# Two of four squares moved behind a norm copy and four exponentials in ScalarE's queue

## The chip, the cores and the metric

The kernel runs on all eight cores of one Trainium2 chip (cores 0 to 3 are one die, cores 4 to 7 the other). Each core works on its own 2048 of the 16384 rows; there is no traffic between cores. The metric is the device time in microseconds (us) of the slowest core, so the other seven count only in that none may be slower.

## What is computed

The reference is one layer: random-feature attention with a residual and a layer norm, then a gated feed-forward block with a residual and a layer norm. Only the first half matters here.

```python
def _rfs(xw, ab, AB, gs):
    dot_products = jnp.einsum('...d,rd->...r', xw, ab[:, None] * gs)
    correction = (0.5 * jnp.sum(xw * xw, axis=-1))[..., None] * (ab * ab)
    return 1.0 / math.sqrt(NUM_RFS) * AB * jnp.exp(dot_products - correction)
weights = _rfs(input_weights, ab, AB, proj_matrix)
feats = _rfs(x, ab, AB, proj_matrix)
return jnp.einsum('bsr,or->bso', feats, weights)
...
x = _layernorm(x + attn(x)); x = _layernorm(x + ffn(x))
```

The same map `_rfs` is applied to the rows `x` and to the output weights `input_weights` (1024 x 1024). It needs for each row half the sum of its squares (the "norm"), a product with the projection, and an exponential.

## The kernel before

The program writes out one queue of instructions for each engine by hand; the order of the calls in the source is the order in each queue. An instruction waits for tokens (semaphore counts) of others.

The feature stage works on four tiles of 512 rows (`xf`, transposed). A unit `feat_unit(t, g)` multiplies tile t with four of the eight chunks of the projection: eight steps dk of four matmuls (L321), into four PSUM banks (banks 0 to 3 and 4 to 7 in turn). `feat_evict` empties the four banks: for each, VectorE forms `arg` = norm times xi plus product (L311), and ScalarE takes the exponential into `fe` (L313). `arg` has two buffers, so the third `arg` waits for the first exponential. The norm of a tile comes from squares on VectorE (`norm_x`), summed over partitions by two matmuls with a matrix of -0.5 (L288, L290), which `norm_x_mm` puts before the seventh of the eight steps, and a copy of the result from PSUM to `sbc` on ScalarE (L293). All `arg` instructions of the tile wait for that copy. For tile 3 the two matmuls go to bank 7.

The output weights `iw` come next. Their squares, `sqw`, are made on ScalarE in four quarters by `norm_w(0)` to `norm_w(3)` (L299, 128 x 2048 each). `w_unit(n)` multiplies them with the projection: eight steps of four matmuls (L366), into four banks of its own. The first, `w_unit(0)`, uses banks 4 to 7, and its fourth matmul opens bank 7. In its middle, behind sixteen matmuls, `norm_w_mm` puts the norm product of the weights: sixteen matmuls (L399) into banks 2 and 3, two for each eighth of `sqw`, so that the third quarter is read from the ninth matmul on and the fourth from the thirteenth on. ScalarE copies the result to `swbc` (L406); `w_evict` empties the banks as `feat_evict` does, with 1024 columns at a time. SyncE's first four loads of `xtok` wait for the last matmul of L399.

After the feature stage come the attention product (L484) with the first layer norm, the gate and up products (L597) and the down product (L886), which together take up the time from about 110 us to the end.

The place of the change in the source before is L424 to L444: the two feature units of tile 2, `norm_w(0)` to `norm_w(3)`, the first unit of tile 3, and the loop over `w_unit`.

Of the kernel before, what the change touches and what calls it, by code (L numbers as in the profile page):

```python
# [86 lines left out]
def build_nc():  # L87
# [57 lines left out]
    def bank(b, n=1):  # L145
        return P[:, b * 512:(b + n) * 512]
# [114 lines left out]
    def load_xt(i):  # L261
        s = i % 4
        first = (ld_iw[3], sw_mm[0]) if i < 4 else ()
        ld_xt[i] = p.dma("sync", f"ld_xt{s}", xtok[:, s * 1024:(s + 1) * 1024],
                         xtok_h[i * 128:(i + 1) * 128, :], *first, z1_read.get(i - 4))
# [20 lines left out]
    def norm_x_mm(t, b):  # L286
        o = (t % 2) * 4096
        p.run("tensor", lambda e: e.matmul(bank(b), mhalf[:, :], sqx[:, o:o + 512], start=True, stop=False),  # L288
              t_sq[t], t_half, freed[b])
        sq_read[t] = p.mark("tensor", lambda e: e.matmul(  # L290
            bank(b), mhalf[:, :], sqx[:, o + 512:o + 1024], start=False, stop=True))
        c = (t % 2) * 512
        s_ready[t] = p.mark("scalar", lambda e: e.activation(  # L293
            sbc[:, c:c + 512], bank(b), AF.Copy), sq_read[t], sbc_used.get(t - 2))
        freed[b] = s_ready[t]

    def norm_w(k):
        a, b = k * 2048, (k + 1) * 2048
        t_sq["w", k] = p.mark("scalar", lambda e: e.activation(sqw[:, a:b], iw[:, a:b], AF.Square), ld_iw[k])  # L299
# [7 lines left out]
    def evict_exp(ps, sb, t_s, rc, width, out, t_mm):  # L307
        s = arg_n[0] % 2
        arg_n[0] += 1
        a = arg[:, s * 1024:s * 1024 + width]  # L310
        t_arg = p.mark("vector", lambda e: e.scalar_tensor_tensor(  # L311
            a, sb, xisc[:, rc:rc + 1], ps, OP.mult, OP.add), t_mm, t_s, t_xis, arg_used.get(s))
        t_out = p.mark("scalar", lambda e: e.activation(  # L313
            out, a, AF.Exp, bias=biasx[:, rc:rc + 1], scale=xisc[:, rc:rc + 1]), t_arg, t_bias)
        arg_used[s] = t_out
        return t_arg, t_out
# [20 lines left out]
    def feat_part(t, rcs, banks, mid=None, at=6):  # L337
        toks = {}
        for dk in range(DK):
            if dk == at and mid is not None:  # L340
                mid((banks[0] + 7) % 8)
            if t == 0 and rcs[0] == 0:
                idle(IDLE.get(dk, 0))
            for rc, b in zip(rcs, banks):
                toks[rc] = feat_mm(rc, dk, t, b)
        return t, rcs, banks, toks

    def feat_unit(t, g, mid=None):
        b0 = 4 * (unit[0] % 2)
        unit[0] += 1  # L350
        return feat_part(t, range(4 * g, 4 * g + 4), range(b0, b0 + 4), mid)

    def feat_evict(t, rcs, banks, toks):
        for rc, b in zip(rcs, banks):
            o = (t % 2) * 512
            freed[b], t_exp[t, rc] = evict_exp(
                bank(b), sbc[:, o:o + 512], s_ready[t], rc, 512,
                fe[:, t * 4096 + rc * 512:t * 4096 + (rc + 1) * 512], toks[rc])
            sbc_used[t] = freed[b]
# [13 lines left out]
    def w_unit(n, mid=None):  # L373
        b0 = 4 * (unit[0] % 2)
        unit[0] += 1
        toks = {}
        for dk in range(DK):
            if dk == 4 and mid is not None:
                mid((b0 + 4) % 8 + 2)
            for j in range(2):  # L380
                for oh in range(2):
                    toks[j] = w_mm(2 * n + j, dk, oh, b0 + 2 * j + oh)
        return b0, toks
# [3 lines left out]
    def w_evict(n, b0, toks):  # L387
        for j in range(2):
            rc = 2 * n + j
            t_arg, t_wexp[rc] = evict_exp(bank(b0 + 2 * j, 2), swbc[:, :], sw_ready[0], rc, 1024,  # L390
                                          wt[:, rc * 1024:(rc + 1) * 1024], toks[j])
            freed[b0 + 2 * j] = freed[b0 + 2 * j + 1] = t_arg
# [38 lines left out]
    norm_w(1)  # L431
    u = feat_unit(2, 1)
    feat_evict(*u)
    norm_w(2)
    norm_w(3)

    u = feat_unit(3, 0, mid=lambda b: norm_x_mm(3, b))
    feat_evict(*u)
    for n in range(4):
        u = w_unit(n, mid=norm_w_mm if n == 0 else None)  # L440
        if n == 0:
            for i in range(4):
                load_xt(i)
        w_evict(n, *u)  # L444
# [510 lines left out]
def _get_nc():  # L955
    global _NC_CACHE
    if _NC_CACHE is None:
        _NC_CACHE = build_nc()
    return _NC_CACHE
# [45 lines left out]
```

How the kernel before makes its waits and increments, by code:

```python
    def wait(self, eng, *tokens):  # L57
        for tok in tokens:
            if tok is None:
                continue
            name, val = tok
            if self.waited.get((eng, name), 0) >= val:
                continue
            self.waited[eng, name] = val
            self.q[eng].append(lambda e, h=self.sem[name], v=val: e.wait_ge(h, v))
# [5 lines left out]
    def mark(self, eng, fn, *tokens, by=1, name=None):  # L71
        self.wait(eng, *tokens)
        name = name or "s_" + eng
        h = self.counter(name)
        self.count[name] += by
        self.q[eng].append(lambda e: fn(e).then_inc(h, by))
        return name, self.count[name]
```

## Time and profile before

| | us |
|---|---|
| median of three runs | 609.4 (609.28 to 609.42) |
| the profiled execution, its own time | 610.9 |
| its span, slowest core (core 6) | 609.3 |
| its span, fastest core (core 2) | 605.9 |
| TensorE busy in the span | 590.8 (97%) |
| VectorE busy | 421.9 (69%) |
| GpSimd busy | 381.9 (63%) |
| ScalarE busy | 202.2 (33%) |

The span runs from the first to the last instruction of a core; the profiled execution's own time holds some 1.6 us more. The page is that of core 6; the rows of the other cores come from the same execution. Start times are counted from each core's own first instruction. Matmuls follow each other every 0.216 us at the full clock while each is shown with 0.38 us, since they overlap in the array.

### The profile page before, as it was taken

How to read it: one execution, taken by the hardware profiler on the slowest of the kernel's cores; microseconds unless marked ns; L12 is line 12 of the kernel's file. 1: busy time of each engine (PE TensorE's matmuls, PEld its weight loads, DVE VectorE, ACT ScalarE, POOL GpSimd, SP SyncE). 2: the span in 40 equal slices, each digit the busy share in tenths (PEclk: the TensorE clock that was granted, in tenths of full speed). 3: DMA queues.
4: the chain of work that ended last, by engine and by line, in shares of the span. 5: the costliest groups of instructions: out<-in, count | busy, mean ns of one | idle time of the engine just before them, and what ended most of it. 6: DMA issues, size and time to landing. Idle time of an engine off the chain costs nothing.

```text
span 609.3 us, 9120 instructions; the slowest of 8 cores (605.9 to 609.3 us)
## 1 busy us (share of the span) xinstructions
PE 590.8 (97%) x2649; PEld 266.1 (44%) x2703; DVE 421.9 (69%) x689; ACT 202.2 (33%) x375; POOL 381.9 (63%) x341
## 2 busy tenths in 40 slices
PE   5999999999999999999999999999999999999995
PEld 1444444444444444444444444444444444444442
DVE  2468323477788777777777777777777678876775
ACT  1234834447853322332232223222320015300243
POOL 9100899400093288999999999999516495604950
PEclk7988999999999999999999999999999999999999
DMA  8999471599930110422422413324424749983433
GB/s 143 155 169 235 154 234 34 169 279 324 232 85 2 69 40 32 164 93 73 165 86 80 165 47 118 116 84 158 146 104 126 254 147 306 318 266 136 175 138 140
DMA packets 45106, 90.79 MB, mean 149 GB/s; under 512 B 19328, under 2 KB 26496, under 8 KB 41728
## 3 DMA queue, kind: packets, MB, share of 16 engines
q1 hardware_dynamic: 36752, 59.52, 31.0%
q0 software_dynamic: 8160, 30.41, 19.3%
q8 instruction: 23, 0.38, 0.3%
q14 instruction: 27, 0.22, 0.1%
q10 hardware_dynamic: 144, 0.26, 0.1%
HBM read 60.82 MB, written 23.59 MB: 139 GB/s over the span
## 4 chain that ended last, share of the span: by engine, by line
PE 94%; DMA 3%; issue 1%; DVE 1%; POOL 0%; ACT 0%; DVEq 0%; ACTq 0%; POOLq 0%
PE P L597 47%; PE P L886 24%; PE P L321 9%; PE P L484 9%; PE P L366 5%; DMA proj<-projT 3%; PE P L399 1%; POOL xf L80 0%; POOL proj L80 0%; PE P L288 0%; PE P L290 0%; ACT junk L781 0%; DVE zh L829 0%; DVE wbuf L652 0%; DVE ebuf L616 0%
## 5 line engine op out<-in xcount | busy, mean ns | idle before, releaser
L597 PE MATMUL P<-x1t,ring 128*128 128x512 bf16 x753 | 180.1, 379 | 1.2 <-DVE ebuf L616 0.4
L210 POOL TENSOR_TENSOR ring<-ring 128x512 bf16<-128x512 bf16 x120 | 135.3, 1160 | 13.1 <-DMA ring<-wgu 9.6
L597 PE MATMUL P<-xsum,ring 128*128 128x512 bf16 x564 | 138.7, 379 | 0.6
L597 PEld LDWEIGHTS P<-x1t,ring 128*128 128x128 bf16 x768 | 75.0, 98 | 91.5 <-issue 1.6
L210 POOL TENSOR_TENSOR stage<-stage 128x512 bf16<-128x512 bf16 x60 | 68.1, 1170 | 46.1 <-DMA stage<-wd 44.2
L597 PEld LDWEIGHTS P<-xsum,ring 128*128 128x128 bf16 x576 | 56.4, 98 | 68.0 <-issue 0.4
L886 PE MATMUL P<-tbuf,hact 128*128 128x512 bf16 x376 | 83.3, 379 | 0.4
L321 PE MATMUL P<-xf,proj 128*128 128x512 bf16 x250 | 63.3, 413 | 6.0 <-ACT lnst L180 5.5
L886 PE MATMUL P<-tbuf,sbuf 128*128 128x512 bf16 x282 | 62.5, 379 | 0.3
L612 ACT ACTIVATE ebuf<-P 128x512 f32<-128x512 f32 x48 | 28.2, 588 | 101.4 <-PE P L597 101.4
L632 ACT ACTIVATE hact<-P 128x512 bf16<-128x512 f32 x48 | 28.5, 597 | 91.7 <-PE P L597 68.2
L886 PEld LDWEIGHTS P<-tbuf,hact 128*128 128x128 bf16 x384 | 37.6, 98 | 45.3
L484 PE MATMUL P<-wt,fe 128*128 128x512 bf16 x251 | 55.2, 379 | 0.3
L616 DVE SCALAR_TENSOR_TENSOR ebuf<-P,ebuf 128x512 f32<-128x512 f32 x48 | 32.9, 686 | 29.9 <-ACT ebuf L612 29.6
L656 POOL TENSOR_TENSOR hact<-wbuf,hact 128x512 bf16<-128x512 f32 x24 | 27.9, 1161 | 40.8 <-DVE wbuf L653 40.4
L321 PEld LDWEIGHTS P<-xf,proj 128*128 128x128 bf16 x256 | 26.5, 104 | 42.1 <-issue 26.7
L886 PEld LDWEIGHTS P<-tbuf,sbuf 128*128 128x128 bf16 x288 | 28.2, 98 | 34.0
L210 POOL TENSOR_TENSOR xsum<-x1t 128x1024 bf16<-128x1024 bf16 x4 | 8.9, 2238 | 53.1 <-DVE lnst L469 53.1
L311 DVE SCALAR_TENSOR_TENSOR arg<-sbc,xisc_sb,P 128x512 f32<-128x512 f32 x32 | 22.9, 746 | 25.4 <-ACT sbc L293 13.2
L484 PEld LDWEIGHTS P<-wt,fe 128*128 128x128 bf16 x256 | 25.0, 98 | 30.2
L620 DVE SCALAR_TENSOR_TENSOR wbuf<-P,ebuf 128x512 f32<-128x512 f32 x48 | 33.2, 692 | 6.6 <-PE P L597 3.6
L618 DVE SCALAR_TENSOR_TENSOR ebuf<-P,ebuf 128x512 f32<-128x512 f32 x48 | 33.2, 692 | 5.0
(94 smaller groups left out, 683.9 us busy)
## 6 DMA issues: line engine op xcount, KB each, us to landing
tbuf<-t_hbm SPq DMA_DIRECT2D x14, 1536.0 KB, 8.6
ring<-wgu POOLq DMA_DIRECT2D x12, 1024.0 KB, 5.3
xtok_sb<-xtok SPq DMA_DIRECT2D x16, 512.0 KB, 5.5
t_hbm<-stage SPq DMA_DIRECT2D x8, 896.0 KB, 4.4
stage<-wd POOLq DMA_DIRECT2D x12, 512.0 KB, 3.6
x_hbm<-x1k SPq DMA_DIRECT2D x16, 256.0 KB, 3.8
xres<-x_hbm SPq DMA_DIRECT2D x16, 256.0 KB, 6.5
out<-zd SPq DMA_DIRECT2D x8, 512.0 KB, 6.2
```

The costliest lines, as they stand in the source:

```text
L210: out[o] = (p.mark(eng, lambda e: e.tensor_tensor(d, a, b, op), *toks, *behind),)
L321: fn = lambda e: e.matmul(bank(b), lhsT, rhs, start=(dk == 0), stop=(dk == DK - 1))
L366: fn = lambda e: e.matmul(bank(b), lhsT, rhs, start=(dk == 0), stop=(dk == DK - 1))
L484: fn = lambda e: e.matmul(bank(b), lhsT, rhs, start=(rc == 0), stop=(rc == RC - 1))
L597: fn = lambda e, dk=dk, lhsT=lhsT, rhs=rhs: e.matmul(bank(b), lhsT, rhs, start=(start and dk == 0), stop=(stop and dk == 3), skip_group_ch ...
L612: c4 = p.mark("scalar", lambda e: e.activation(eb, bank(bB), AF.Copy, scale=sc), t4, eb_free.get(par))
L616: e1 = p.mark("vector", lambda e: e.scalar_tensor_tensor(eb, bank(bC), -sc, eb, OP.mult, OP.add), t5, c4)
L618: e2 = p.mark("vector", lambda e: e.scalar_tensor_tensor(eb, bank(bA), sc, eb, OP.mult, OP.add), t1, e1)
L620: w1 = p.mark("vector", lambda e: e.scalar_tensor_tensor(wb, bank(bZ), sc, eb, OP.mult, OP.add), t6, e2, wb_free.get(par), st_stage[3])
L632: return p.mark("scalar", lambda e: e.activation(h[i, j], src, AF.Silu, scale=1.0 / 127.0), *tokens)
L656: wb_free[par] = p.mark("gpsimd", lambda e: e.tensor_tensor(h[1, 1], wb, h[1, 1], OP.mult), w3, sg)
L886: fn = lambda e, lhsT=lhsT, rhs=rhs, s=s, b=b: e.matmul(bank(b), lhsT, rhs, start=(s == 0), stop=(s == HP - 1))
```

## The change

`norm_w(2)` now stands behind the call of the first unit of tile 3 (and so behind the norm copy that this call puts into ScalarE's queue), and `norm_w(3)` behind that unit's evictions. No other line changes.

```diff
     u = feat_unit(2, 1)
     feat_evict(*u)
+
+    u = feat_unit(3, 0, mid=lambda b: norm_x_mm(3, b))
     norm_w(2)
+    feat_evict(*u)
     norm_w(3)
-
-    u = feat_unit(3, 0, mid=lambda b: norm_x_mm(3, b))
-    feat_evict(*u)
     for n in range(4):
```

ScalarE's queue from the second quarter's square to the copy of the weights' norm, as a difference (+ is now, - was before; names as above; `P` is PSUM):

```order
 L299 ACTIVATE sqw<-iw 128x2048 [waits ld_iw1]
 L313 ACTIVATE fe<-arg,biasx,xisc_sb 128x512 [waits s_vector] x4
+L293 ACTIVATE sbc<-P 128x512 [waits s_tensor]
 L299 ACTIVATE sqw<-iw 128x2048 [waits ld_iw2]
+L313 ACTIVATE fe<-arg,biasx,xisc_sb 128x512 [waits s_vector] x4
 L299 ACTIVATE sqw<-iw 128x2048 [waits ld_iw3]
-L293 ACTIVATE sbc<-P 128x512 [waits s_tensor]
-L313 ACTIVATE fe<-arg,biasx,xisc_sb 128x512 [waits s_vector] x4
 L406 ACTIVATE swbc<-P 128x1024 [waits s_tensor]
```

The copy `sbc` moved ahead of the third square, and the four exponentials moved ahead of the fourth.

TensorE's queue in the norm product of the weights (L399), the same matmuls in the same order:

```order
 L399 MATMUL P<-sqw,mhalf 128x512 [waits s_vector] x2
-L399 MATMUL P<-sqw,mhalf 128x512 x14
+L399 MATMUL P<-sqw,mhalf 128x512 x6
+L399 MATMUL P<-sqw,mhalf 128x512 [waits s_scalar]
+L399 MATMUL P<-sqw,mhalf 128x512 x3
+L399 MATMUL P<-sqw,mhalf 128x512 [waits s_scalar]
+L399 MATMUL P<-sqw,mhalf 128x512 x3
```

Before, a wait for the copy `sbc` at an earlier matmul covered all four squares; now the ninth and the thirteenth matmul wait for ScalarE themselves, for the third and the fourth quarter.

## Rows read from the trace of the kernel before

**Rows 1.** The page, chain that ended last, shares of the span by engine (core 6).

```profile
PE 94%; DMA 3%; issue 1%; DVE 1%; POOL 0%; ACT 0%; DVEq 0%; ACTq 0%; POOLq 0%
```

**Rows 2.** All cores: us from first to last instruction, mean granted TensorE clock.

```profile
core 0: 609.1 us, clock 0.988
core 1: 609.1 us, clock 0.991
core 2: 605.9 us, clock 0.988
core 3: 607.2 us, clock 0.988
core 4: 608.9 us, clock 0.982
core 5: 607.3 us, clock 0.988
core 6: 609.3 us, clock 0.983
core 7: 606.5 us, clock 0.985
```

**Rows 3.** TensorE timeline, cores 0, 1, 1, 2, 3, 4: start, us, group, [idle before].

```profile
70.07 4.64 PE L366 MATMUL P<-iw,proj 128*128 128x512 bf16 x13 [2.02 <-ACT sbc L293]
...
70.82 2.97 PE L366 MATMUL P<-iw,proj 128*128 128x512 bf16 x13 [2.02 <-ACT sbc L293]
73.62 3.91 PE L399 MATMUL P<-sqw,mhalf 128*128 128x512 bf16 x16
...
69.66 2.96 PE L366 MATMUL P<-iw,proj 128*128 128x512 bf16 x13 [1.59 <-ACT sbc L293]
...
71.10 2.97 PE L366 MATMUL P<-iw,proj 128*128 128x512 bf16 x13 [1.61 <-ACT sbc L293]
...
75.79 3.62 PE L399 MATMUL P<-sqw,mhalf 128*128 128x512 bf16 x16
```

**Rows 4.** TensorE timeline of core 6, at 54 us and from 70 us on.

```profile
54.37 0.43 PE L290 MATMUL P<-sqx,mhalf 128*128 128x512 bf16 x1
...
70.44 0.38 PE L290 MATMUL P<-sqx,mhalf 128*128 128x512 bf16 x1
...
72.39 3.62 PE L366 MATMUL P<-iw,proj 128*128 128x512 bf16 x16
75.85 3.91 PE L399 MATMUL P<-sqw,mhalf 128*128 128x512 bf16 x16
```

**Rows 5.** ScalarE timeline, core 6; the last row is core 0's copy.

```profile
54.90 0.60 ACT L293 ACTIVATE sbc<-P 128x512 f32<-128x512 f32 x1 [1.82 <-PE P L290]
...
68.72 3.69 ACT L299 ACTIVATE sqw<-iw 128x2048 bf16<-128x2048 bf16 x2
72.32 0.58 ACT L293 ACTIVATE sbc<-P 128x512 f32<-128x512 f32 x1
73.84 1.52 ACT L313 ACTIVATE fe<-arg,biasx,xisc_sb 128x512 bf16<-128x512 f32 x2 [0.94 <-DVE arg L311]
...
79.85 1.02 ACT L406 ACTIVATE swbc<-P 128x1024 f32<-128x1024 f32 x1 [2.73 <-PE P L399]
...
69.35 0.57 ACT L293 ACTIVATE sbc<-P 128x512 f32<-128x512 f32 x1
```

**Rows 6.** Busy by stretch, cores 1, 6, 6, 0; TensorE's clock follows POOL busy.

```profile
50.00:64.00 14.00, 14.00 (x66) 6.27 (x65) 9.66 (x13) 9.22 (x10) 1.44 (x2) 1.00 1.01 279
...
50.00:64.00 14.00, 13.91 (x54) 5.77 (x54) 9.13 (x13) 8.35 (x9) 2.04 (x2) 0.81 0.99 269
...
80.00:160.00 80.00, 79.58 (x364) 36.28 (x371) 46.64 (x94) 42.48 (x76) 33.33 (x31) 1.00 0.78 215
...
70.10:73.40 3.30, 3.30 (x8) 1.11 (x9) 2.79 (x4) 2.29 (x4) 2.63 (x3) 0.50 0.00 0
```

**Rows 7.** VectorE timeline of core 6, the four arg of tile 3's first unit.

```profile
73.00 1.41 DVE L311 SCALAR_TENSOR_TENSOR arg<-sbc,xisc_sb,P 128x512 f32<-128x512 f32 x2 [5.09 <-ACT sbc L293]
74.76 1.45 DVE L311 SCALAR_TENSOR_TENSOR arg<-sbc,xisc_sb,P 128x512 f32<-128x512 f32 x2 [0.35 <-ACT fe L313]
```

## The prediction

> **What bounds the kernel now.** I read the page's chain of waits first: 94% of the span of the slowest core (core 6) is TensorE's own work [rows 1]. An edit on ScalarE is therefore worth only what TensorE waits for it, and I looked for such a wait at the edit's place, 66 to 80 us, on every core. The spans come next [rows 2]: 605.9 to 609.3 us, the slowest being core 6 (609.3), core 0 and core 1 (609.1 each) and core 4 (608.9). The metric is the slowest core, so a wait that only some cores have is worth only what it moves of that maximum.
>
> The timelines of TensorE show two kinds of core. On cores 0 to 3 the first `w_unit` stops after three matmuls, before its fourth, for 2.02, 2.02, 1.59 and 1.61 us, and what ends the wait is the norm copy `sbc` (L293) [rows 3]. The fourth matmul opens bank 7, and bank 7 is the bank from which that copy reads. On cores 4 to 7 there is no such wait: on core 6 the sixteen matmuls of L366 start at 72.39 and take 3.62 us, which is 15 steps of 0.216 and one of 0.38, without a hole [rows 4].
>
> The copy is late because ScalarE's queue has two squares of 1.9 us each ahead of it. On core 6 the pair starts at 68.72 and the copy at 72.32 [rows 5]; TensorE had ended the norm product (L290) at 70.44 + 0.38 = 70.82 [rows 4]. With an idle ScalarE the copy starts 0.10 us behind the product: the copy at 54.90 follows the product of 54.37 + 0.43 = 54.80 [rows 4, 5].
>
> Why only cores 0 to 3 stop there follows from the clock. From 50 to 64 us core 1 had its full clock (1.00, the 2.4 GHz level) and core 6 had 0.81 [rows 6]. TensorE of cores 4 to 7 reached `w_unit` late enough that ScalarE kept up with it. The page "TensorE: Matmul & The Clock Gate" of the Trainium skill (Part 1, the HAM clock gate) describes a limiter that takes a whole die to 13/16 of the clock when at least three of its cores run dense matmuls, and that holds it while the load lasts. The 0.81 fits the first half of that; the second half does not hold here, since core 6 has 1.00 over 80 to 160 us [rows 6].
>
> **The change part by part.** The same four squares are computed, with the same durations. Only ScalarE's order changes: copy, third square, four exponentials, fourth square, in place of third and fourth square, copy, four exponentials. The queues of VectorE, GpSimd and SyncE are the same instruction for instruction; SyncE's loads of `xtok` wait for the end of the norm product of the weights, as before, and move with it.
>
> *Gained, the wait for bank 7.* The copy runs behind the product at once, so it ends near 71.5 us on core 6, where bank 7 is wanted at 72.39 + 3 x 0.216 = 73.04. On all cores the distance from product to `w_unit` is the same eight matmuls, so the wait goes everywhere: 2.02, 2.02, 1.59 and 1.61 us on cores 0 to 3, nothing on 4 to 7.
>
> *Gained, the slow restart of core 0.* After its wait core 0 runs at 0.50 of the clock (the 1.2 GHz level) from 70.10 to 73.40 [rows 6]; its thirteen matmuls take 4.64 us where those of core 2 take 2.96 [rows 3]. That is 1.67 us more for core 0, gone with the wait that came before it.
>
> *Gained, a small hitch.* The norm product of the weights (L399) takes 3.91 us on cores 6 and 1 and 3.62 on core 4 [rows 3, 4]. Its second matmul opens bank 3, freed by the fourth of VectorE's `arg` instructions, which ends at 74.76 + 1.45 = 76.21 on core 6 [rows 7]. With the copy earlier that instruction ends near 75.6 (below), ahead of the 76.06 at which it is wanted. So 0.29 us goes on cores 6, 1, 2 and 3.
>
> *Added, a wait of TensorE for the fourth square.* Its quarter feeds the last four of the sixteen matmuls of L399. I walk ScalarE's queue on core 6, with steps from its own rows: a square takes 1.90 us but gives way to the next instruction after 1.80 (a pair is 3.69), an exponential 0.81 and 0.71 (a pair is 1.52), and an instruction of another engine follows 0.10 to 0.11 behind its input [rows 5, 7]. Copy 70.92 to 71.52. Third square 71.42 to 73.32. First exponential 73.22 (its `arg` has been ready since 72.8), second 73.93 to 74.74. There are only two `arg` buffers, so the third `arg` starts behind the first exponential at 74.14 and the fourth behind the second at 74.85, ending at 75.60. Third exponential 74.98, fourth 75.69. Fourth square 76.40 to 78.30. TensorE starts a matmul 0.15 us behind what frees it (on core 0 the copy ends at 69.35 + 0.57 = 69.92 and the matmul starts at 70.07 [rows 3, 5]), so at 78.45. Without hitch it wants that operand at 72.39 + 16 x 0.216 + 12 x 0.216 = 78.44. The new wait is thus 0.01 us: the order is on time with nothing to spare. Since the copy, the eight matmuls and the exponentials hang on the same product on every core, the same holds on all eight. The bounds are 0 (the fourth square lands in time) and 1.90 us (one whole square late); I take 0.01, because every step of the walk has its own row. If it slips, it costs microsecond for microsecond on every core. Behind the fourth square in the queue stands only the copy `swbc` (L406), which waits for the same norm product anyway: before, ScalarE sat idle for 2.73 us ahead of it on core 6 [rows 5].
>
> *The sum by core.* Core 0: 609.1 - 2.02 - 1.67 = 605.4. Core 1: 609.1 - 2.02 - 0.29 = 606.8. Core 2: 605.9 - 1.59 - 0.29 = 604.0. Core 3: 607.2 - 1.61 - 0.29 = 605.3. Core 4 stays at 608.9, core 5 at 607.3, core 7 at 606.5. Core 6: 609.3 - 0.29 + 0.01 = 609.0. The slowest goes from 609.3 to 609.0, although four cores gain 1.9 to 3.7 us. The profiled execution took 610.9 us against the span of 609.3; less 0.3 it would take 610.6. The median of the three runs is 609.4, 1.5 us below the profiled one, and nothing shows which core was slowest in them. By the same difference it goes to 609.1.
>
> **The rivals.**
> *The slowest core of the timed runs is one that waits.* The timed runs are 1.5 us faster than the profiled one. If the die of cores 4 to 7 had more of its clock in them, its cores came to `w_unit` early too, waited as cores 0 to 3 did, and the slowest loses its wait: 1.9 (core 2) to 2.3 us (core 1), less what the next core allows. For it: cores 0 and 1 are within 0.2 us of core 6, and the four full-clock cores all wait. Against it: in the one execution that shows the cores, two of the four slowest have no wait at all. That gives 609.4 - 2.0 = 607.4, with 607.1 for a core such as core 1. Part of it could be lost later, where VectorE and GpSimd are full in the first units of the gate product. Chance 0.28.
>
> *A further stretch at 0.81 of the clock.* The wait of 1.6 to 2 us on cores 0 to 3 is a pause in the load of their die. Without it all four multiply without a hole from 50 us on, and the die may be held back once more. The price is from the stretch on core 6: 0.19 of the clock over some 14 us [rows 6] is 2.7 us, so 609.1 + 2.7 = 611.8. It decides if the slowest die is hit for over 8 us (1.5 us of loss, to eat the 0.3 and pass 0.2%). Against it: cores 4 to 7 already run through 66 to 80 us without a pause and core 6 has 1.00 from 80 to 160 [rows 6]. Chance 0.07. The page named above, taken at its word (the limit holds while the load lasts), would give such a stretch on both dies and for long; by 0.81 over the whole span the kernel would not be near its present time, so the trace has answered that.
>
> *The fourth square comes late.* The walk ends 0.01 us past due. If VectorE's `arg` were later by 1.5 us in most runs, all cores would wait about 1.5 us in L399, and cores 4 to 7 have no gain to set against it: 610.6 or more, slower. The rows leave errors of tenths, not of 1.5 us. Chance 0.03.
>
> That the edit does not do what it says I leave out: the order of ScalarE shows it word for word.
>
> **How the numbers follow.** The forecast has a chance of 0.62: the maximum is held by cores without the wait, 609.1 us, with a range of its own from 608.4 (core 6 not the slowest and the next one a little lower) to 610.0 (a wait of some tenths for the fourth square on every core, and the scatter between executions). The first rival has 0.28, the two on the other side 0.10. Within 0.2% (1.2 us, about what a measurement of this kernel can tell from no change) lies the forecast, so same 0.62, faster 0.28, slower 0.10. The range for 8 in 10 reaches down to 607.1, to take in the first rival, and up to 610.1.
>
> **What would show it.** In the profile after: no wait before the fourth matmul of the first `w_unit` on any core; the copy 0.1 us behind L290; L399 at 3.6 to 3.7 us on all cores (over 3.9 means that the fourth square is late); no 0.50 of the clock on core 0 near 70 us; and cores with full clock over 50 to 64 us some 2 us ahead of the others at the end. The prediction is wrong if the slowest core drops by 1.5 us or more, which would mean that the timed runs are decided by cores that wait, or if a core's L399 shows a hole of a microsecond.

## The result, and the profile after

The change makes the kernel faster by 3.5 us: 605.96 us median of six runs (605.71 to 608.37) against 609.47 for the kernel before, also six (609.28 to 610.25). The ratio is 0.9946, with a 95% interval from 0.9935 to 0.9957. The prediction was 609.1 us, with a range from 607.1 to 610.1 and the largest chance on "no change": it was wrong, and the time lies below its range. The ratios and intervals of this document leave out five later executions of 637 to 729 us, in which the cores of one die had mean clocks down to 0.81 (with them no median moves by more than 0.1 us).

The chain of waits on the page of the slowest core (core 1) still is TensorE's work; [rows 1] had 94%.

```profile
PE 92%; DMA 3%; ACT 1%; DVE 1%; issue 1%; POOL 0%; DVEq 0%; ACTq 0%; POOLq 0%
```

The spans and mean clocks of all cores, which answer to [rows 2]:

```profile
core 0: 602.2 us, clock 0.997
core 1: 604.5 us, clock 0.990
core 2: 602.5 us, clock 0.991
core 3: 603.9 us, clock 0.991
core 4: 601.8 us, clock 0.996
core 5: 603.6 us, clock 0.996
core 6: 601.6 us, clock 0.993
core 7: 603.1 us, clock 0.996
```

Core 6, the slowest before with 609.3 us, has 601.6; core 4, for which I had forecast no gain, went from 608.9 to 601.8. Their mean clocks rose too, from 0.983 and 0.982 to 0.993 and 0.996.

TensorE's timeline on core 1, which answers to [rows 3] and [rows 4] (start, us, group, and in brackets the idle time before, if any):

```profile
65.72 0.38 PE L290 MATMUL P<-sqx,mhalf 128*128 128x512 bf16 x1
65.94 1.89 PE L321 MATMUL P<-xf,proj 128*128 128x512 bf16 x8
67.66 3.62 PE L366 MATMUL P<-iw,proj 128*128 128x512 bf16 x16
71.12 3.62 PE L399 MATMUL P<-sqw,mhalf 128*128 128x512 bf16 x16
```

There is no wait ahead of the fourth matmul of L366 and no hitch in L399. All eight cores show 3.62 us for both groups.

ScalarE and VectorE on the same core, which answer to [rows 5] and [rows 7]:

```profile
66.20 0.60 ACT L293 ACTIVATE sbc<-P 128x512 f32<-128x512 f32 x1
66.69 1.90 ACT L299 ACTIVATE sqw<-iw 128x2048 bf16<-128x2048 bf16 x1
68.49 1.51 ACT L313 ACTIVATE fe<-arg,biasx,xisc_sb 128x512 bf16<-128x512 f32 x2
70.24 1.52 ACT L313 ACTIVATE fe<-arg,biasx,xisc_sb 128x512 bf16<-128x512 f32 x2 [0.24 <-DVE arg L311]
71.66 1.89 ACT L299 ACTIVATE sqw<-iw 128x2048 bf16<-128x2048 bf16 x1
...
69.39 1.45 DVE L311 SCALAR_TENSOR_TENSOR arg<-sbc,xisc_sb,P 128x512 f32<-128x512 f32 x2 [0.63 <-ACT fe L313]
```

The fourth square ends at 71.66 + 1.89 = 73.55. Its matmul is the thirteenth of L399 and due at 71.12 + 12 x 0.216 = 73.71; 0.15 us behind the square is 73.70. So the order is on time with 0.01 us to spare.

The stretches that answer to [rows 6], of core 1 and then of core 6 (TensorE's clock stands behind POOL's busy time):

```profile
50.00:64.00 14.00, 14.00 (x67) 6.30 (x65) 9.42 (x14) 9.54 (x11) 1.46 (x2) 1.00 1.00 272
66.00:73.00 7.00, 7.00 (x34) 3.17 (x33) 2.86 (x4) 6.76 (x8) 6.35 (x6) 1.00 0.41 146
...
50.00:64.00 14.00, 13.86 (x65) 6.16 (x64) 8.25 (x12) 9.93 (x11) 5.01 (x5) 1.00 0.95 281
```

Core 6 has its full clock from 50 to 64 us here, where it had 0.81 before. The edit acts from 63 us on at the earliest (the third square of before starts at 63.45 us on the earliest core seen), so it cannot have changed the clock at 50 us of the same execution. Either the executions differ, or the one profiled before was a rare one. That was the first question to the chip.

### The profile page after: what moved, and what is told of

Same layout as the page of the kernel before. It is cut to its first block, busy times and chain, and to the rows that moved or that the text cites. A ratio compares the mean times of both kernels' runs of the same rounds, so it can differ in the third digit from the quotient of the medians.

```text
span 604.5 us, 9176 instructions; the slowest of 8 cores (601.6 to 604.5 us)
## 1 busy us (share of the span) xinstructions
PE 588.7 (97%) x2703; PEld 264.8 (44%) x2703; DVE 422.4 (70%) x689; ACT 201.9 (33%) x375; POOL 382.0 (63%) x341
## 4 chain that ended last, share of the span: by engine, by line
PE 92%; DMA 3%; ACT 1%; DVE 1%; issue 1%; POOL 0%; DVEq 0%; ACTq 0%; POOLq 0%
PE P L597 46%; PE P L886 24%; PE P L484 9%; PE P L321 7%; PE P L366 5%; DMA proj<-projT 3%; PE P L399 1%; ACT sqw L299 0%; POOL xf L80 0%; DVE arg L311 0%; ACT fe L313 0%; DVE z L504 0%; ACT ebuf L612 0%; ACT hact L632 0%; POOL proj L80 0%
## 5 line engine op out<-in xcount | busy, mean ns | idle before, releaser
L321 PE MATMUL P<-xf,proj 128*128 128x512 bf16 x256 | 58.8, 388 | 5.8 <-ACT lnst L180 5.1
```

Source lines behind the costliest of these rows:

```text
L321: fn = lambda e: e.matmul(bank(b), lhsT, rhs, start=(dk == 0), stop=(dk == DK - 1))
```

## The experiments

Three theories stood against each other. **A**: nearly every execution of the kernel before has the wait of 2.0 us on all cores, and on some of them the clock halves at the restart, as core 0 showed. **B**: the 3.5 us are mostly the stretches at 0.81, which the kernel before has and the one after has not. **C**: a pause costs its length and nothing more, and the rest is lost elsewhere. Each ratio below is against the kernel before on the same chip: 609.58 us for the first four runs, 609.42 for the last four. Differences to the order of after (605.96) compare executions on different chips; the three medians of before (609.47, 609.58 and 609.42) say that this is good to some 0.2 us.

### The kernel before again

No edit.

> The kernel before, unchanged, for the span and clock of every core in every execution. Theory A (the wait costs its own length, and on some cores the slow restart as well): executions in which both dies have their full clock from 30 to 65 us show a wait of about 2.0 us ahead of the fourth matmul of the first w_unit on all eight cores, and on one or more of them a stretch of 3.4 us at 0.50 right behind it; slowest span 607.5 to 608.5, time 609.4. Theory B (a limit of the die, stretches at 0.81): the executions before have such stretches at 30 to 65 us nearly always, costing 1 to 6 us a core, and those after have none; the wait itself then explains under 1 us of the difference of 3.5.

Measured: 609.60 us, ratio 0.9998 (0.9989 to 1.0007). TensorE's timeline of core 4, and below it that of core 0:

```profile
64.94 0.81 PE L366 MATMUL P<-iw,proj 128*128 128x512 bf16 x3
67.78 4.65 PE L366 MATMUL P<-iw,proj 128*128 128x512 bf16 x13 [2.02 <-ACT sbc L293]
72.26 3.62 PE L399 MATMUL P<-sqw,mhalf 128*128 128x512 bf16 x16
...
69.95 2.97 PE L366 MATMUL P<-iw,proj 128*128 128x512 bf16 x13 [2.02 <-ACT sbc L293]
```

Two stretches of core 4, with TensorE's clock behind POOL's busy time as before:

```profile
50.00:64.00 14.00, 13.86 (x65) 6.17 (x64) 8.16 (x12) 10.02 (x11) 4.39 (x4) 1.00 0.94 283
68.00:71.20 3.20, 3.20 (x9) 1.18 (x8) 2.59 (x4) 2.38 (x4) 3.06 (x3) 0.50 0.63 215
```

All eight cores wait 2.02 us. No core has a stretch at 0.81. Four of the eight (1, 3, 4 and 6) fall to 0.50 of the clock, the 1.2 GHz level, within 0.8 us of the end of the pause, stay there for 3.4 us and take 4.65 us for thirteen matmuls where the other four take 2.97. Theory B falls here: without any stretch at 0.81 the time is what it was. The profiled execution of the first profile was the odd one. Over the 50 timed executions of the kernel before behind these medians, on two chips, the slowest took 610.04 us and none of the 400 mean clocks is under 0.987, while the first profile has 610.9 us and 0.982 and 0.983 on cores 4 and 6.

One thing did not come as theory A had it. I expected a slowest span of 607.5 to 608.5, and the slowest core of this profile has 607.1 us and is not one of the four:

```profile
core 3: 606.7 us, clock 0.988
core 4: 605.4 us, clock 0.993
...
core 7: 607.1 us, clock 0.991
```

The four that restart slowly had come to the norm product first (L290 at 63.0 to 64.1 us, the others at 65.2 to 66.3), and they end at 605.4 to 606.7 us, the others at 606.5 to 607.1. (The mean clocks also hold stretches at 0.50 that every kernel here has: at 8 to 16 us on some cores, core 3 among them, and behind 596 us on all, where TensorE has little left to do.) This execution, with 608.79 us, is the third fastest of the 50.

### The pause filled with work

```diff
     for n in range(4):
+        if n == 0:
+            fill(9, 4)     # nine matmuls into bank 4, before it is opened
         u = w_unit(n, mid=norm_w_mm if n == 0 else None)
```

The same nine matmuls were put into the order of before and into the order of after.

> The order of before, with nine matmuls added into bank 4 (which the first w_unit overwrites) ahead of the first w_unit: 9 x 0.216 = 1.94 us of work where TensorE waited for some 2.0 us. The wait for the copy stays as an event but TensorE is busy through nearly all of it. Theory A: the copy is no earlier, so the 2.0 us stay lost, but no slow restart follows: 609.4 less 1.1 to 1.7 = 607.7 to 608.3. Theory B: nothing changes in the early stretches at 0.81, so 609.4. Theory C (the clock plays no part, the rest of the 3.5 us is lost later, at 165 to 190 us): 609.4 too, with a wait of 1 to 2 us in the first units of L597.

> The order of after, with the same nine matmuls ahead of the first w_unit: 1.94 us of added work and no wait. Theory A and C: 606.0 + 1.9 = 607.9, every core at its full clock near 70 us. Theory B: 607.9 if the stretches at 0.81 stay away. Together with the run that has the order of before and the nine matmuls it shows what a pause costs beyond its length: A expects the two at about the same time (within 0.4 us), C expects the other to be 1.5 us slower.

Measured: 608.17 us for the order of before with nine matmuls (ratio 0.9976, 0.9967 to 0.9986) and 607.73 us for the order of after with them (0.9969, 0.9956 to 0.9981). TensorE in the first (core 0) and in the second (core 1); L441 is the added work:

```profile
67.07 2.11 PE L441 MATMUL P<-xf,mhalf 128*128 128x512 bf16 x9
69.02 3.86 PE L366 MATMUL P<-iw,proj 128*128 128x512 bf16 x16
...
67.72 2.10 PE L441 MATMUL P<-xf,mhalf 128*128 128x512 bf16 x9
69.66 3.62 PE L366 MATMUL P<-iw,proj 128*128 128x512 bf16 x16
```

This is the run that decides between A and C. In the order of before, the added work gives nothing to the result and the copy comes no earlier, and yet the kernel is 1.4 us faster than without it: TensorE is busy for the time in which it paused. On all eight cores the first matmul of L366 behind L399 starts 11.32 or 11.33 us behind L290, as it does on the cores of the kernel before that restart at full clock; only the slow restart is gone. No core of either kernel has a stretch at 0.50 in the middle. The two differ by 0.44 us, and the rows give 0.24 (3.86 against 3.62 us, what is left of the wait) and 0.29 (the hitch in L399, still 3.91 us in the first).

### Only part of the pause filled

The same edit with `fill(3, 4)`.

> The order of before with three matmuls instead of nine ahead of the first w_unit: TensorE still cannot go past the copy, so the first 2.3 us (wait and hitch) stay lost, but the pause itself shrinks from 2.02 to about 1.4 us. Theory A (a pause can be followed by a slow restart, and only a long one): between the kernel with nine (608.2) and the one with none (609.6). If 1.4 us of pause still slow the clock as 2.0 us do: 609.6, and some cores with 0.50 in the profile; if not: 608.2 to 608.3 and none. Theory C (no part for the clock): 609.6 with no core at 0.50.

Measured: 608.22 us, ratio 0.9981 (0.9972 to 0.9990). TensorE of core 2, and the stretch behind the pause:

```profile
68.03 0.81 PE L366 MATMUL P<-iw,proj 128*128 128x512 bf16 x3
70.21 2.97 PE L366 MATMUL P<-iw,proj 128*128 128x512 bf16 x13 [1.37 <-ACT sbc L293]
...
70.20:73.40 3.20, 3.18 (x14) 1.28 (x14) 2.83 (x4) 2.15 (x3) 3.06 (x4) 1.00 0.66 228
```

Three matmuls shorten the pause from 2.02 to 1.37 us, and no core restarts slowly. The time is that of the kernel with nine. What the pause costs beyond its length thus is there at 2.02 us and gone at 1.37; where between, was not tried. (In the first profile cores 2 and 3 paused for 1.59 and 1.61 us and show no 0.50 either, but that is one core each.)

### The fourth square directly behind the third

```diff
     norm_w(2)
-    feat_evict(*u)
     norm_w(3)
+    feat_evict(*u)
```

> The order of after, with the fourth square moved up again to stand directly behind the third: copy, third square, fourth square, four exponentials. The copy is on time, but the third and fourth arg come 1.8 us later, so that TensorE waits about 1.0 us ahead of the first and 0.5 us ahead of the second matmul of L399 (banks 2 and 3). Theory A: 606.0 + 1.5 = 607.5 if a pause of that length does not slow the clock, up to 609.2 if it does. Theory B and C: 607.5.

Measured: 607.48 us, ratio 0.9962 (0.9949 to 0.9974). TensorE of core 0:

```profile
66.89 3.62 PE L366 MATMUL P<-iw,proj 128*128 128x512 bf16 x16
71.31 0.38 PE L399 MATMUL P<-sqw,mhalf 128*128 128x512 bf16 x1 [0.81 <-DVE arg L311]
72.01 3.40 PE L399 MATMUL P<-sqw,mhalf 128*128 128x512 bf16 x15 [0.33 <-DVE arg L311]
```

The second matmul of L399 starts at 72.01 where 66.89 + 17 x 0.216 = 70.56 was due: 1.45 us late, in two pauses, and the time is 1.5 us over that of the order of after. The copy alone is not the whole change; the exponentials must come ahead of the fourth square.

### One part of the change alone

The third square stays ahead of the copy; only the fourth moves.

```diff
+    norm_w(2)
     u = feat_unit(3, 0, mid=lambda b: norm_x_mm(3, b))
-    norm_w(2)
     feat_evict(*u)
     norm_w(3)
```

(This difference is against the order of after.)

> One part of the change alone: only the fourth square moves behind the exponentials, the third stays ahead of the copy. By the walk: bank 7 is waited for 0.38 us, the fourth arg comes 0.30 us late, the fourth square 0.32 us late; together 1.0 us in three short pauses. Theory A: no slow restart after pauses of 0.4 us, 606.0 + 1.0 = 607.0. A theory in which the gain belongs to the copy's place alone expects 606.4.

Measured: 606.50 us, ratio 0.9953 (0.9939 to 0.9966). TensorE of core 0:

```profile
67.89 2.97 PE L366 MATMUL P<-iw,proj 128*128 128x512 bf16 x13 [0.22 <-ACT sbc L293]
70.69 3.05 PE L399 MATMUL P<-sqw,mhalf 128*128 128x512 bf16 x12
73.92 1.02 PE L399 MATMUL P<-sqw,mhalf 128*128 128x512 bf16 x4 [0.17 <-ACT sqw L299]
```

The three delays are as walked: the copy's 0.38, then 0.30 in the group of twelve (3.05 us where 2.75 is without a hole), then 0.34. That is 1.0 us, but the median lies only 0.5 over the order of after; the mean of all cores' spans rose by 0.7 (603.2 to 603.9). The number by itself is nearer to the 606.4 of the theory that the copy's place is all that counts, and the interval (605.7 to 607.4 us) holds both. What speaks against that theory is the previous run, where the copy is on time and 1.5 us are lost, and the two later delays in the rows above. Why 0.3 to 0.5 us of the walked 1.0 do not arrive at the end stays open. Most of the gain of 3.5 us comes with the fourth square alone, because it is the half that brings the pause from 2.0 us down to 0.2 (a delay of 0.4).

### Both squares behind the exponentials, in both orders

```diff
-    norm_w(2)
     feat_evict(*u)
+    norm_w(2)
     norm_w(3)
```

The other kernel has `norm_w(3)` before `norm_w(2)`, so that the ninth matmul of L399 waits for both squares at once.

> The order of after, with both squares behind the four exponentials, third before fourth. By the walk the ninth matmul of L399 waits 0.5 us for the third square and the thirteenth 0.9 us for the fourth: 606.0 + 1.45 = 607.4. Theory A: no core at 0.50, since both pauses are under 1 us. Theory C: 607.4 too.

> As the kernel with both squares last, but with the fourth square made before the third, so that the same work leaves one pause of 2.3 us at the ninth matmul of L399 instead of two short ones. Theory A: the pause costs its 2.3 us and, on about half or more of the cores, a slow restart (0.50 for 3.4 us, 1.4 to 1.7 us): 609.5 to 610. Theory C (a pause costs its length and nothing more, the order of before was slow by something tied to the copy or to bank 7): 606.0 + 2.3 = 608.3.

Measured: 607.30 us for the third before the fourth (ratio 0.9966, 0.9953 to 0.9978), 609.69 us for the fourth before the third (1.0005, 0.9995 to 1.0014). TensorE of core 0 in the first:

```profile
69.53 1.89 PE L399 MATMUL P<-sqw,mhalf 128*128 128x512 bf16 x8
71.83 1.02 PE L399 MATMUL P<-sqw,mhalf 128*128 128x512 bf16 x4 [0.42 <-ACT sqw L299]
73.63 1.02 PE L399 MATMUL P<-sqw,mhalf 128*128 128x512 bf16 x4 [0.78 <-ACT sqw L299]
```

The two matmuls are 0.57 and 0.94 us late, 1.51 together, and no core of the first kernel shows 0.50 here. Theories A and C expected the same of it, so it tests the walk and not them. In the second, core 4 and core 0, with the stretch of core 4 behind its pause:

```profile
75.04 3.52 PE L399 MATMUL P<-sqw,mhalf 128*128 128x512 bf16 x8 [2.21 <-ACT sqw L299]
...
73.20 1.89 PE L399 MATMUL P<-sqw,mhalf 128*128 128x512 bf16 x8 [2.21 <-ACT sqw L299]
...
75.10:78.30 3.20, 3.20 (x8) 1.08 (x9) 0.00 (x0) 0.00 (x0) 2.63 (x4) 0.50 0.34 120
```

Here the copy is on time, bank 7 is free, and the pause stands in another place and has another cause. Still the kernel is as slow as the one before. Its pause delays L399 by 2.4 us (73.20 against 69.10 + 8 x 0.216 = 70.83); the time is 3.7 us over the order of after, where theory C had 608.3 us. Four of eight cores (1, 4, 6 and 7) fall to 0.50, and here the slowest core (core 1, 608.3 us) is one of them. This moves the surplus with the pause, and theory C falls for good.

## Why the prediction was wrong, step by step

**The wait for bank 7: right, and more common than I had it.** I counted it on cores 0 to 3 only. All eight cores have it, with 2.02 us, in the execution without a stretch at 0.81. The first profile shows why cores 4 to 7 lacked it. The copy stands behind the pair of squares, so what counts is when the pair starts against L290. On core 6, where TensorE had 0.81 of its clock from 50 to 64 us [rows 6], it starts 1.72 us ahead of L290 (68.72 against 70.44); on core 0, with its full clock over these 14 us, it starts 0.45 us behind it:

```profile
65.75 3.69 ACT L299 ACTIVATE sqw<-iw 128x2048 bf16<-128x2048 bf16 x2
...
65.30 0.38 PE L290 MATMUL P<-sqx,mhalf 128*128 128x512 bf16 x1
```

I also took the idle time as the delay. It is counted from the shown end of the third matmul, 0.38 us behind its start, while the next would have started 0.216 behind it, so an idle time of 2.02 us delays TensorE by 2.18.

**The hitch in L399: right.** 3.91 us became 3.62 on the cores that had it, 0.29 us.

**The fourth square: right.** The walk gave a start 5.96 us and an end 7.86 us behind the start of L290; the rows of after have 71.66 - 65.72 = 5.94 and 73.55 - 65.72 = 7.83. No core waits for it. Neither rival on the slow side showed itself, and no stretch at 0.81 followed.

**The slow restart: sized right, placed wrong.** I had 1.67 us, for core 0 alone, as an accident of that core. The runs show it on four of eight cores behind a pause of 2.0 or 2.2 us. What a core loses in all is read from the start of L290 to the first matmul of L366 behind L399; the pairs of rows are core 1 of the order of after, then cores 0 and 4 of the kernel before again:

```profile
65.72 0.38 PE L290 MATMUL P<-sqx,mhalf 128*128 128x512 bf16 x1
...
74.57 9.66 PE L366 MATMUL P<-iw,proj 128*128 128x512 bf16 x44
...
65.18 0.38 PE L290 MATMUL P<-sqx,mhalf 128*128 128x512 bf16 x1
...
76.50 7.72 PE L366 MATMUL P<-iw,proj 128*128 128x512 bf16 x34
...
63.00 0.38 PE L290 MATMUL P<-sqx,mhalf 128*128 128x512 bf16 x1
...
75.72 8.58 PE L366 MATMUL P<-iw,proj 128*128 128x512 bf16 x39
```

That is 8.85 us after the change, 11.32 before it on a core that restarts at full clock and 12.72 on one that does not, and each of the eight cores of both profiles agrees within 0.01. A core loses 2.47 us without the slow restart and 3.87 with it. The 1.40 between them (1.68 less the hitch of 0.29, which a core with the slow restart does not have) are what the kernels with nine and with three matmuls won (1.4 us, interval 0.9 to 2.0, and 1.2 us, interval 0.6 to 1.7). Half of the cores at each figure would be 3.2 us on average; over the 50 executions of before and the six of after the mean of the eight spans fell from 606.3 to 603.2 us, by 3.1.

The median of the slowest core fell by 3.5, so in most executions the slowest core should be one with the slow restart. No trace shows this; the profile with the wait on all cores is a counterexample, and with 608.79 us it lies only 2.8 over the order of after. The mean clocks speak for it indirectly. In 22 of the 50 executions of before the slowest core has 0.987 to 0.989, as core 3 above, and in 24 it has 0.994 or 0.995. In the 45 executions of the seven kernels whose profiles show no slow restart (the order of after among them) no core is under 0.990, and the slowest one has 0.994 or 0.995 once.

**The maximum: here the prediction failed.** "The maximum is held by cores without the wait" had the chance of 0.62. It was read from one execution, in which the die of cores 4 to 7 ran at 0.81 of the clock twice. That made TensorE late, hid the wait on four cores, and put two of those at the top. The runs showed in its place that all eight cores wait and each loses 2.47 or 3.87 us, so that no core is left to hold the maximum at 609. I had written down that the timed runs were 1.5 us faster than the profiled one, which was the sign that this execution was not like them, and gave it too little weight.

**The first rival was the true case, but too small.** It gave 2.0 to 2.3 us, since it took the wait and the hitch and left the restart out, though core 0 had shown its price. With that term it would have been 2.02 + 1.67 = 3.7 us, 605.7 us; that this is near the 605.96 measured needs the slow restart on the slowest core, which is likely but not shown by a trace.

The page "TensorE: Matmul & The Clock Gate" of the Trainium skill (Part 1, the HAM clock gate) has the limiter at 13/16 hold while dense matmuls last. No profile here shows that: in ten profiles the 0.81 stands in one, and only before 67 us, though TensorE of core 6 is busy for 79.58 of the 80 us from 80 to 160 us [rows 6]. Beyond these ten traces the question stays open.

## What to carry to other kernels

Ask of each pause on TensorE what comes behind it: in this kernel one pause of 2.0 or 2.2 us cost 3.5 to 3.7 us in all, while two short ones that delayed TensorE by 1.5 us together cost 1.3 to 1.5. Read what a wait costs from start to start, not from the idle time. Before adding up gains by core, compare the mean clocks and the time of the profiled execution with those of the timed runs, for a wait that half of the cores lack may be hidden rather than absent. In a queue that serves two consumers, split a long job so that each part lands just ahead of its reader: here the order copy, square, exponentials, square leaves none of them late, and each of the four other orders that were tried delays TensorE by 1.0 to 2.4 us.

## What the runs showed of the hardware that I had not expected

The stretch at 0.50 of the clock (the 1.2 GHz level) lasts 3.4 us and follows pauses of 2.02 and 2.21 us on four of eight cores each. It does not begin with the first matmul behind the pause: over nine cores it begins between 0.1 us before the end of the pause and 1.1 us behind it, so part of it falls on later matmuls. It followed none of 1.37 us, nor pairs of 0.81 and 0.33 or of 0.42 and 0.78 us, in one profile of eight cores each. Which core is hit changes between executions, and what decides it stays open. Work without use in the pause avoids it: nine matmuls made the kernel before 1.4 us faster and three made it 1.2 us faster.
